# A fused attention and feed-forward kernel on one core: all of x kept in SBUF, Gram products of batches 1 to 4 moved ahead of the first up product, vectors loaded as rows, steps written out

**Trace summary.** One profiled execution on the slowest core, in us unless ns is written; L12 is line 12 of the kernel. 1 busy time (PEld: TensorE's weight loads), 2 busy tenths in 40 slices (PEclk: granted clock), 3 DMA queues, 4 the chain that ended last, 5 costly groups with the idle time before them and its releaser, 6 DMA issues.

```text
span 227.5 us, 4502 instructions
## 1 busy us (share of the span) xinstructions
PE 198.6 (87%) x1387; PEld 180.9 (80%) x1387; DVE 164.8 (72%) x479; ACT 127.6 (56%) x381; POOL 135.1 (59%) x176
## 2 busy tenths in 40 slices
PE   6733786999999899989998999999998999899940
PEld 6723676899989798979897999889997989788640
DVE  0216652687777888687868887789768977797895
ACT  3020232847275757675657655784669375968561
POOL 8500466046469565967496749675787479657231
PEclk9995898899999999999999999999999999999995
DMA  5373020000300030011201030104010101010112
GB/s 158 53 99 118 0 76 19 1 3 1 92 4 35 11 115 27 1 46 61 80 0 46 33 105 0 46 0 138 0 49 1 48 3 46 0 50 0 48 46 92
DMA packets 13361, 9.98 MB, mean 44 GB/s; under 512 B 1744, under 2 KB 11216, under 8 KB 13344
## 3 DMA queue, kind: packets, MB, share of 16 engines
q1 hardware_dynamic: 11920, 8.59, 11.7%
q0 software_dynamic: 416, 0.86, 2.3%
q10 hardware_dynamic: 1008, 0.33, 0.6%
HBM read 5.58 MB, written 4.19 MB: 43 GB/s over the span
## 4 chain that ended last, share of the span: by engine, by line
PE 61%; ACT 13%; DVE 10%; DMA 6%; issue 5%; SPq 2%; ACTq 0%; DVEq 0%
PE down_ps L907 19%; PE prep_ps L907 14%; PE up_ps L907 14%; PE z_ps L907 9%; DMA X<-in_L_attn_x 6%; ACT res L571 4%; DVE st L692 3%; ACT z_sq L549 3%; ACT hT L590 3%; PE turn_ps L1018 2%; PE turn_ps L992 2%; DVE x1T_lo L841 2%; ACT x1T_hi L639 2%; DVE x L697 1%; SPq L387 1%
## 5 line engine op out<-in xcount | busy, mean ns | idle before, releaser
L907 PE MATMUL down_ps<-w_sb,hT 128*128 128x128 f32 x496 | 61.1, 277 | 0.1
L907 PEld LDWEIGHTS down_ps<-w_sb,hT 128*128 128x128 f32 x496 | 58.4, 192 | 1.2 <-DVE y2n L697 0.4
L590 ACT ACTIVATE hT<-up_ps,b_sb 128x512 f32<-128x512 f32 x64 | 41.4, 683 | 2.2 <-PE up_ps L907 1.9
L509 POOL TENSOR_TENSOR x1b<-x,b_rows 128x512 f32<-128x512 f32 x16 | 20.5, 1284 | 22.4 <-DVE x L697 22.4
L907 PE MATMUL up_ps<-x1T_hi,w_hi 128*128 128x512 f32 x64 | 26.7, 417 | 4.3 <-ACT hT L590 4.3
L498 POOL TENSOR_TENSOR xu<-X,u_rows 128x512 f32<-128x512 f32 x16 | 19.4, 1214 | 14.6 <-DVE u_rows L688 14.6
L483 POOL TENSOR_TENSOR y2g<-y2n,gamma_rows 128x512 f32<-128x512 f32 x14 | 17.9, 1281 | 13.5 <-DVE y2n L697 13.5
L571 ACT ACTIVATE res<-y,nb,rstd 128x128 f32<-128x128 f32 x60 | 24.7, 484 | 2.1 <-POOL nb L471 2.1
L907 PE MATMUL up_ps<-x1T_lo,w_hi 128*128 128x512 f32 x64 | 25.3, 396 | 0.0
L907 PE MATMUL up_ps<-x1T_hi,w_lo 128*128 128x512 f32 x64 | 25.2, 394 | 0.0
L549 ACT ACTIVATE z_sq<-z_ps 128x128 f32<-128x128 f32 x64 | 16.9, 273 | 14.2 <-PE z_ps L907 14.0
(11 more groups left out here) (137 smaller groups left out, 433.5 us busy)
## 6 DMA issues: line engine op xcount, KB each, us to landing
X<-in_L_attn_x SPq DMA_DIRECT2D x8, 512.0 KB, 4.2
out<-res SPq DMA_DIRECT2D x15, 256.0 KB, 2.0
w_sb<-in_L_ffn_w POOLq DMA_DIRECT2D x2, 256.0 KB, 12.6
out<-res SPq DMA_DIRECT2D x2, 128.0 KB, 1.9
bv_rows<-in_L_attn_bv SPq DMA_DIRECT2D x3, 64.0 KB, 4.1
w_raw<-in_L_attn_Wv ACTq DMA_DIRECT2D x2, 64.0 KB, 2.6
w_raw<-in_L_attn_Wk ACTq DMA_DIRECT2D x2, 64.0 KB, 5.0
w_raw<-in_L_attn_Wo POOLq DMA_DIRECT2D x1, 64.0 KB, 5.7
```

What stands on the lines that cost most here:

```text
L509: pool.tensor_tensor(x1b2[(s + 1) % 2][:, :, :], x1[:, :, :], rows(b2_rows[:, :]), ALU.add).then_inc(x1b2_out, 1)
L590: act.activation(hT[:, k, :], up_ps[k % len(up_ps)][:, :], ACT.Relu, bias=b1_sb[:, k:k + 1]).then_inc(relu_out, 1)
L907: return pe.matmul(o, lhsT, rhs, start=start, stop=stop)
```

**Old kernel.**

| what | value |
|---|---|
| time, median of 3 runs | 229.26 us (229.18 to 229.55) |
| time of the profiled execution | 229.25 us, span 227.5 us |
| TensorE matmul busy | 198.6 us (87%) |
| VectorE busy | 164.8 us (72%) |
| GpSimd busy | 135.1 us (59%) |
| ScalarE busy | 127.6 us (56%) |
| TensorE busy, 60 to 200 us | 136.18 of 140 us |
| moved by DMA | 9.98 MB, mean 44 GB/s |

**Computes.**

```python
z(W, b) = x + x @ W.T + b                  # for q, k1, k2, v1, v2; split into heads
S1 = k1.T @ v1 / n;  S2 = k2.T @ v2 / n    # per batch and head, 8 x 8
S12 = S1 * S2
y1 = q @ S1 * mean(v2); y2 = S12.sum(rows)
y3 = q @ S2 * mean(v1); y4 = q @ S12
a = layernorm(y1*g1 + y2*g2 + y3*g3 + y4*g4) * ln_g + ln_b
x1 = layernorm(x + a @ Wo.T + bo)
f = relu(x1 @ w1[0] + b1[0]) @ w2[0] + b2[0]
y2 = layernorm(x1 + f) * gamma + beta
out = layernorm(x1 + y2)
```

**Patch.** All eight batches of x have a place in SBUF and are loaded one behind the other at the start. The vectors are loaded as rows of two small tiles and brought into columns, and the gates onto all partitions, by two products on TensorE; GpSimd makes the masks of the heads from them. Each batch has its own place for the Gram product. Gram products 2, 3 and 4 run in step -1, in banks of PSUM that the up products use later; those of batches 5 to 7 stay in the steps. The z product of group 1 moves from step -1 to step 0, the hi and lo parts of PQ of batch 1 from step -1 to step 0, and the loop becomes straight code. The queues of the loads of Wk1, Wk2, bv1, bv2, bo and the columns change; the first weight-keeping products on TensorE are 12 in place of 8, those of step -1 fall away. The diff, cut:

```diff
-PERIOD = 4
+EARLY = 5
...
-        X = [sb(f"X{i}", [128, SEQ_TILES, XW]) for i in range(2)]
-        G_sb = sb("G_sb", [128, XW])
+        X = sb("X", [128, BATCHES, SEQ_TILES, XW])
+        G_sb = sb("G_sb", [128, BATCHES, XW])
...
-            return early_ps if isinstance(b, int) and b == 1 else prep_ps
+            return {1: up_ps[2], 2: up_ps[0], 3: up_ps[1], 4: up_ps[0]}.get(b, prep_ps)
+        def ev_bank(b):
+            return up_ps[2] if b == 1 else prep_ps
...
-                self.prep = c == -1 or (c != 0 and c % 2 == 0 and has(2))
-                self.gram = c != -1 and c % 2 == 1 and has(3)
+                self.prep = n == -1 or (n != 0 and n % 2 == 0 and has(2))
+                self.ready = 1 if n == 0 else self.prepared() if self.prep and n != -1 else None
+                self.gram = n % 2 == 1 and has(3) and self.seq(3) >= EARLY
...
-        def run_steps(eng, body):
-            first, loops = 2, (GROUPS - 5) // PERIOD
-            for c in range(-2, first):
-                body(Step(c))
-            with eng.Fori(0, loops) as i:
-                for c in range(first, first + PERIOD):
-                    body(Step(c, i))
-            for c in range(first + loops * PERIOD, GROUPS):
-                body(Step(c))
-        ATTN_ROWS = 16 * (4 + 1)
-        FFN_ROWS = 16 * 6
+                return (self.n + k) // SEQ_GROUPS
+        def run_steps(body):
+            for n in range(-2, GROUPS):
+                body(Step(n))
...
-            load_x(0, 0)
-            for i, v in enumerate((bv1, bv2, bv1)):
-                sp.dma_start(bv_rows[:, i, :], spread(v)).then_inc(bv_loaded, 16)
+            load_x(0)
+            for i, w in enumerate((Wk1, Wk2)):
+                sp.dma_start(w_raw[:, 2 + i, :], w[:, :]).then_inc(kv_loaded, 16)
+            for i, v in enumerate((bk1, bk2, ln_g, ln_b, bq)):
+                sp.dma_start(vec_rows[i:i + 1, :], row(v)).then_inc(vec_loaded, 16)
             for i, g in enumerate((g1, g3, g4, g2)):
-                sp.dma_start(gcols[:, i:i + 1],
-                             g.rearrange("(h o) -> h o", o=1).to_broadcast([HEADS, HEAD])).then_inc(attn_rows, 16)
-            sp.dma_start(AqT[:, C:C + 1], column(bq)).then_inc(attn_rows, 16)
-            load_x(1, 1)
+                sp.dma_start(g_row[:, i, :], row(g)).then_inc(vec_loaded, 16)
+            sp.dma_start(vec_rows[5:9, :], b1[0, :].rearrange("(k c) -> k c", c=128)).then_inc(vec_loaded, 16)
+            for b in range(1, BATCHES):
+                load_x(b)
...
+            pool.wait_ge(const_set, 4)
+            pool.wait_ge(cols_ready, 1)
+            pool.tensor_tensor(gmask[:, :, :].rearrange("p i (h j) -> p i h j", j=HEAD),
+                               g_rows[:, :, :].unsqueeze(3).to_broadcast([128, 4, HEADS, HEAD]),
+                               head_cols(), ALU.mult).then_inc(masks_ready, 1)
...
-            for i, w in enumerate((Wv1, Wv2, Wk1, Wk2)):
+            for i, w in enumerate((Wv1, Wv2)):
                 act.dma_start(w_raw[:, i, :], w[:, :]).then_inc(kv_loaded, 16)
+            for i, v in enumerate((bv1, bv2)):
+                act.dma_start(bv_rows[:, i, :], spread(v)).then_inc(bv_loaded, 16)
+            act.dma_start(bo_rows[:, :], spread(bo)).then_inc(bo_loaded, 16)
...
-                wait(act, ev_done, b)
-                wait(act, EV_out, b)
-                act.activation(G_sb[:, :], gram_bank(b)[:, 0:XW], ACT.Copy).then_inc(G_out, 1)
+                act.activation(G_sb[:, b, :], gram_bank(b)[:, 0:XW], ACT.Copy).then_inc(G_out, 1)
...
-                if st.c == -1:
+                if st.n == -1:
                     xT_upper(1)
+                    gram_out(2)
+                    gram_out(3)
...
-                if st.c == -1:
-                    squares(1)
-                elif st.prep:
-                    PQ_upper(st.prepared())
+                if st.ready is not None:
+                    PQ_upper(st.ready)
...
-                if st.c == -1:
-                    PQ_upper(1)
+                if st.n == -1:
+                    gram_out(4)
...
+            dve.wait_ge(vec_turned, 1)
+            dve.tensor_copy(g_rows[:, :, :].rearrange("p i h -> p (i h)"), vec_ps[:, 9:73])
+            dve.tensor_copy(cols[:, :], vec_ps[:, 0:9]).then_inc(cols_ready, 1)
...
+                if st.n == -1:
+                    split_w1()
+                if st.prep and st.n != -2:
+                    s_out(dve, st.prepared())
+                if st.n == -2:
                     prepare(dve, 0)
+                    u_row()
                     xT_rest(0)
-                    u_row()
-                    split_w1()
+                    PQ_rest(0)
...
+            def turn_vectors():
+                pe.wait_ge(vec_loaded, VECTORS)
+                pe.transpose(vec_ps[:, 0:9], vec_rows[:, :], ident[0:9, 0:9])
+                mm(vec_ps[:, 9:73], scale_row[:, :], g_row[:, :, :].rearrange("p i h -> p (i h)")).then_inc(vec_turned, 1)
...
+            def gram(b, tiles):
+                pe.wait_ge(x_loaded[b], 16)
+                if b == 4:
+                    pe.wait_ge(G_out, 3)
+                if b >= EARLY:
+                    pe.wait_ge(PQlo_out, b)
+                for t in tiles:
+                    last = mm(gram_bank(b)[:, 0:XW], X[:, b, t, 0:C], X[:, b, t, :],
                               start=(t == 0), stop=(t == SEQ_TILES - 1))
-                last.then_inc(gram_done, 1)
+                if tiles[-1] == SEQ_TILES - 1:
+                    last.then_inc(gram_done, 1)
 
             def up(n, k):
 
-                if isinstance(n, int) and n == 0:
+                if n == 0:
                     pe.wait_ge(w1_split, 2)
+                    pe.wait_ge(G_out, EARLY)
...
+                if st.n == -2:
                     pe.wait_ge(consts, 1)
-                    keep_warm(8)
+                    keep_warm(12)
                     pe.wait_ge(consts, 2)
-                    gram(0, 16, 0, turn_kv)
+                    gram(0, range(0, 4))
+                    turn_kv()
+                    gram(0, range(4, SEQ_TILES))
+                    turn_vectors()
                     pe.wait_ge(A_ready, 1)
                     gram_av(0)
-                    turn_x(0, 16, 0, 0)
+                    turn_x(0)
                     turn_o()
-                if st.c == -1:
+                    ak_e(0)
+                    output_rows()
+                    gram(1, range(SEQ_TILES))
+                    attention_matrix(0)
+                    centered(0)
+                    return
+                if st.n == -1:
                     gram_av(1)
+                    gram(2, range(0, 3))
                     product(0, 0, lambda: ak_e(1))
-                elif st.nxt and st.c != 0:
+                    turn_x(1)
+                    gram(2, range(3, SEQ_TILES))
+                    gram(3, range(SEQ_TILES))
+                    attention_matrix(1)
+                    gram(4, range(0, 4))
+                    centered(1)
+                    turn_x1(0, True)
+                    gram(4, range(4, SEQ_TILES))
+                    return
+                if st.nxt:
                     product(n + 1, st.seq(1), (lambda: gram_av(st.prepared())) if st.prep else None)
                 if st.cur:
                     up(n, 0)
-                if st.prep and st.c != -1:
+                if st.prep:
                     ak_e(st.prepared())
                 if st.cur:
                     up(n, 1)
                     up(n, 2)
                     up(n, 3)
-                if st.c == -2:
-                    output_rows()
-                    gram(1, 16, 1, lambda: None)
-                elif st.nxt2:
-                    turn_x(n + 2, st.loads(2), st.slot(2), s % 2)
-                if st.c == -1:
-                    keep_warm(9)
-                    product(1, 0, lambda: attention_matrix(1))
+                if st.nxt2:
+                    turn_x(n + 2)
                 if st.cur:
 
                     wait(pe, y2n_out, n)
@@ -1070,17 +1074,14 @@
                         if t == 1 and st.last:
                             last.then_inc(down_done, 1)
                     last.then_inc(down_done, 1)
...
-                if st.c == -2:
-                    attention_matrix(0)
-                    centered(0)
                 if st.gram:
-                    gram(st.seq(3), st.loads(3), st.slot(3), lambda: turn_x1(n + 1, True))
+                    gram(st.seq(3), range(0, SEQ_TILES // 2))
+                    turn_x1(n + 1, True)
+                    gram(st.seq(3), range(SEQ_TILES // 2, SEQ_TILES))
                 elif st.nxt and st.nxt2:
                     turn_x1(n + 1, True)
-                if st.c == -1:
-                    centered(1)
-            run_steps(pe, body)
+            run_steps(body)
```

More of the change, by code:

```diff
@@ L78, in build @@
         Wog = sb("Wog", [128, 128])
-        bv_rows = sb("bv_rows", [128, 3, 128])
+        bv_rows = sb("bv_rows", [128, 2, 128])
```

(138 more changed lines are left out.)

89 lines of the change are left out of this document (40 added, 49 removed).

**Outcome.** The kernel now needs 5.5% less time.

| | before | after |
|---|---|---|
| median | 229.67 us (10 runs, 228.39 to 233.15) | 217.0 us (10 runs, 216.03 to 217.92) |
| span of the profiled execution | 227.5 us | 215.8 us |

The ratio of after to before is 0.945, 95% interval 0.9413 to 0.9487: the kernel became 5.5% faster.

The account below looks back on a forecast made before the run. Bounds: a chain of loads and small steps until the first up product, then TensorE, busy almost throughout. 229.26 - 7 - 2 - 3.2 + 1.5 = 218.5 us, 8 times in 10 between 213.5 and 224 us.

Parts of the forecast that it names:

- Term 1: Opening: vectors loaded as rows let batch 1 land at 13.5 to 14 us instead of 20.9; 7 us less.
- Term 2: Opening: second z product leaves the stretch between x1 and first up product, runs while x1T is split; about 2 us less.
- Term 3: Steps: three Gram products, 5.4 us of TensorE, move into the opening's waits; 60% counted, 3.2 us less.
- the loop, put at nothing: Steps: writing them out as straight code was forecast to change the time by nothing.
- 1.5 us of additions: Added work: turning the vectors, masks on GpSimd, second product's squares ahead of the first ReLUs; 1.5 us more.
- The way to a slower kernel: Opening: six further batch loads delay the weights, first up product at about 50 us; about 236 us, slower given 0.08.

**Why the prediction was right.**

**The outcome.** The time fell from 229.67 to 217.0 us, where 218.5 us was forecast. The main cause is the loading of the vectors as rows, which takes away the waits for single-element columns in the opening: with that alone undone in the changed kernel (columns again, with the masks made on VectorE from them, the batches behind them) the time was 223.15 us, and the profile showed the first z product at 29.14 us instead of 21.48. That is half of the gain by the medians (6.2 of 12.7 us) and three fifths by the profiled spans (7.2 of 11.7 us). Undone one at a time, by the spans, the rows are worth 7.2 us, the moved Gram products 2.4, the place of the second z product 1.2; writing out the steps of the kernel before took 0.7 us out of them. The four add up to 11.5 of the 11.7 us. That they do so this closely is partly luck: undoing the rows or the Gram products lowers TensorE's clock for some products as well, so the four are not independent.

**Term 1, the rows: 7 us forecast, 6.5 us measured before the first z product, 6 to 7 us when undone.** The prediction put batch 1's landing at 13.5 to 14 us instead of 20.9; it came at 14.7 us. The way there was luck: an issue at about 9 us and 4.7 us under way were forecast, the trace shows an issue at 5.80 us and 8.9 us under way, two misses that nearly cancel. And two waits had to go together, which the prediction named but did not price apart. With batch 1 asked for ahead of the narrow loads in the kernel before, its Gram product ran 7.7 us earlier and the time stayed (ratio 0.9975), since the columns for the masks landed only at 18.1 us. With the rows kept and batch 1 asked for last, landing at 25.75 us, 4.8 us later than in the kernel before, the time was 229.32 us. Once both were free, another wait came up: the vector rows land at 10.72 us, TensorE stands for 2.1 us for them, and the four products after it take 1.98 us where they took 1.10 us, at a granted clock of 0.50 between 12 and 13 us. Batch 1's Gram product starts at 16.04 us, 1.3 us after the landing, behind TensorE's own work.

**Term 2, the second z product: 2 us forecast for taking it out of the stretch between x1 and the first up product, 2.2 us measured net.** Between the end of x1 and its turned copy 3.6 us went (4.40 to 0.81), and the first step gave 1.37 us back. Moving the product back cost 1.5 us by the medians. The rest is put down here to its speed, which no run tests apart from its place: in the kernel before the stretch from its start to its end took 3.40 us at a granted clock of 0.77 between 35 and 40 us, 0.34 of it another product in its middle; put back into the changed kernel, where Gram products keep TensorE busy, it took 2.14 us at full clock. The prediction did not count the clock at all.

**Term 3, the Gram products: 3.2 us forecast, 60% of 5.4 us of TensorE time; 2.4 us measured.** The steps after the first lost 2.87 us, but with the three Gram products back only 2.4 us of it returned, 45% of their TensorE time, at 219.9 us. The prediction's reason for taking less than all, that part of the chain in a step runs over ScalarE and VectorE, is tested by no run. The rest, 0.4 to 0.7 us, is the loop, put at nothing: the kernel before with only its steps written out had steps shorter by 0.7 us in sum, too little to be seen in its time (ratio 0.9995). So the steps came out only 0.3 us short of the forecast because two misses lay on opposite sides.

**The 1.5 us of additions were mis-sized as a net term.** The squares of the second product, put ahead of the first ReLUs, cost nothing that shows: TensorE is busy for all of the 10 us from 30 to 40 us, and its chain has no wait for ScalarE there. The 1.37 us by which the first step grew are TensorE's own work: the second z product (1.90 us) and the last half of Gram product 4 (0.90 us) came in, a centering product (1.23 us) went out, 1.57 us in sum on the chain of waits. The turning of the vectors and the masks on GpSimd are inside the 6.5 us of the opening; with the columns back TensorE did not have to wait for rows, and the four products after them began at 8.86 us instead of 11.20. How much of this lies on the path no run shows. After the first step the forecast stood at 7 + 2 - 1.5 = 7.5 us; the trace shows 8.86 us. This 1.4 us, less the 0.3 us that the steps brought short of the forecast, is the difference between the 10.7 us forecast and the 11.7 us that the spans show.

**The way to a slower kernel did not open.** Six more batch loads were to end at 42 us and to hold up the weights until then. The DMA engines were almost idle from 25 us on (share 0.02 between 25 and 30 us), so the seven batches took about 3 us each and not 4.7. The weights were 8.2 us under way instead of 12.6, and VectorE began to split them at 22.19 us without a wait. The columns had slowed them: with columns again and the same seven batches behind them the weights were 11.6 us under way, and the DMA engines moved 132 GB/s between 10 and 15 us instead of 291.

**The small packets.** Packets under 512 B fell from 1744 to 641 in the whole execution, and the rate of the opening rose as above. The Trainium skill, "DMA: Bandwidth & Descriptors", section "Specifications", puts the smallest transfer for a DMA engine's full rate at 512 B; the trace agrees in direction (132 GB/s with the columns, 291 with the rows). How long one such packet takes no run here shows.

**What to carry to other kernels.**

Before one late load is moved, list everything that is late at the same moment. Here two waits lay side by side, for batch 1 and for the masks: freeing batch 1 alone in the kernel before gained nothing (230.19 against 229.44 us), and asking for it last in the changed kernel cost all that had been won (229.32 us). Waits that cannot be removed in an opening are a place for work out of the steps, if the data are there in time; three products of 1.8 us each gave 2.4 us back, and kept TensorE's clock up for what followed (with them gone from there, the next product took 2.96 us instead of 1.90). Read such a change by the distances between repeated events of the program: between two kernels with the same steps they agreed within 0.03 us, where the times of one kernel spread over 2 to 5 us.

**What the runs showed of the hardware that had not been expected.**

- Batch 1, 512 KB, took 13.4 to 14.4 us to land behind single-element column loads, and 8.9 us behind the rows; a column of 0.5 KB itself took up to 13.0 us. Without columns ahead of it a batch load took between 4.0 us, alone (in the kernel before, issued at 31.1 us), and 12.0 us, as one of the seven issued in a row, which between 10 and 25 us moved 264 to 291 GB/s.
- The longer waits of TensorE in the opening were often paid twice. After standing still for 6.5 us it was granted 0.50 of its clock, and the centering products took 2.05 us instead of 1.10; after 10.4 us a Gram product took 3.83 us instead of 1.8. After a short wait it varied: the wait for the vector rows was 2.12, 2.30, 1.96 and 2.00 us in four kernels (the changed one, and this with the Gram products back, with the second z product back, with batch 1 last), and the same four products after it took 1.98, 1.41, 1.72 and 1.13 us. So the length of the last wait does not decide alone, and what does is open. The Trainium skill, "TensorE: Matmul & The Clock Gate", Part 1, names two levels, 1.2 and 2.4 GHz; the trace agrees, 0.50 and 1.00 being what it shows in stretches that do not mix.
- With the batch loads issued one behind the other, the issuing queue itself stood: in the kernel with batch 1 last, its third load in the row occupied the queue for 5.34 us, so that a load issued last left 13 us after the first and landed at 25.75 us.
